# Expert stage: the convolution's scaled copies and halo on ScalarE instead of GpSimd

## The diff under test

Eight scaled copies a turn and the halo copy go to ScalarE (`scaled`, `halo`), `tap` gets one buffer for each half and tap, and GpSimd keeps six sums (`sum_taps`), the first of each half reading taps 0 and 1. The copies stand at three places of ScalarE's program.

```diff
-        tap = sb("tap", [P, MT])
+        tap = sb("tap", [P, 2, 4, MT])
...
-        tap_ok = cnt("tap_ok", 15, 1)
+        tap_ok = cnt("tap_ok", 9, 1)
+        acc_ok = cnt("acc_ok", 6, 6)
...
-            def convolve(k, c, t, n):
-
-                shifted = xi[:, c, t * B:t * B + MT]
-                ready(tap_ok, tap_ok.at(k, n))
-                pool.tensor_scalar(tap[:] if t else acc[:, c], shifted, taps[:, c, t:t + 1], None,
-                                   ALU.mult).then_inc(tap_ok.sem, 1)
-                if t:
-                    pool.wait_ge(tap_ok.sem, tap_ok.at(k, n + 1))
-                    pool.tensor_tensor(acc[:, c], acc[:, c], tap[:], ALU.add).then_inc(tap_ok.sem, 1)
+            def sum_taps(k, c, t):
+
+                ready(acc_ok, acc_ok.at(k, 3 * c + t - 1))
+                pool.wait_ge(tap_ok.sem, tap_ok.at(k, 4 * c + t + 1))
+                pool.tensor_tensor(acc[:, c], acc[:, c] if t > 1 else tap[:, c, 0], tap[:, c, t],
+                                   ALU.add).then_inc(acc_ok.sem, 1)
...
-                    for c, t, n in (((0, 0, 0), (0, 1, 1)), (), ((0, 2, 3),), ((0, 3, 5),), ((1, 0, 7), (1, 1, 8)),
-                                    ((1, 2, 10),), ((1, 3, 12),), ())[j]:
-                        convolve(k1, c, t, n)
-                    if j == 6:
-                        ready(tap_ok, tap_ok.at(k1, 14))
-                        pool.tensor_copy(xi[:, :, 0:HALO], xi[:, :, MT:MT + HALO]).then_inc(tap_ok.sem, 1)
+                    for c, t in (((0, 1),), ((0, 2),), ((0, 3),), ((1, 1),), ((1, 2),), ((1, 3),), (), ())[j]:
+                        sum_taps(k1, c, t)
...
+            def scaled(k, c, t):
+
+                if c == t == 0:
+                    act.wait_ge(xi_ok.sem, xi_ok.at(k))
+                act.wait_ge(acc_ok.sem, acc_ok.at(k, 3 * c + max(t, 1) - 6))
+                act.activation(tap[:, c, t], xi[:, c, t * B:t * B + MT], ACT.Copy,
+                               scale=taps[:, c, t:t + 1]).then_inc(tap_ok.sem, 1)
+
+            def halo(k):
+                act.wait_ge(tap_ok.sem, tap_ok.at(k, 8))
+                act.activation(xi[:, :, 0:HALO], xi[:, :, MT:MT + HALO], ACT.Copy).then_inc(tap_ok.sem, 1)
...
                 if has_experts(kk):
                     main(k, p, 0)
+                if has_routing(kk):
+                    for t in range(4):
+                        scaled(k1, 0, t)
+                if has_experts(kk):
                     main(k, p, 1)
...
                     weighed_sum(k - 1)
+                if has_routing(kk):
+                    for t in range(2):
+                        scaled(k1, 1, t)
                 if has_experts(kk):
                     main(k, p, 2)
...
                     rows(k - 1)
+                if has_routing(kk):
+                    for t in range(2, 4):
+                        scaled(k1, 1, t)
+                    halo(k1)
                 if has_experts(kk):
                     main(k, p, 5)
```

More of the change, by code:

```diff
@@ L312, in _ @@
             pool.wait_ge(consts, 5)
-            pool.wait_ge(inner_load, 16 * 4)
             hid_ok.give(pool)
-            tap_ok.give(pool)
+            acc_ok.give(pool)
             def ready(c, value):
@@ L372, in body @@
                     if j == 0:
-                        ready(xi_ok, xi_ok.at(k1))
                         ready(xc_ok, xc_ok.at(k1, 0))
-                    for c, t, n in (((0, 0, 0), (0, 1, 1)), (), ((0, 2, 3),), ((0, 3, 5),), ((1, 0, 7), (1, 1, 8)),
-                                    ((1, 2, 10),), ((1, 3, 12),), ())[j]:
-                        convolve(k1, c, t, n)
-                    if j == 6:
-                        ready(tap_ok, tap_ok.at(k1, 14))
-                        pool.tensor_copy(xi[:, :, 0:HALO], xi[:, :, MT:MT + HALO]).then_inc(tap_ok.sem, 1)
+                    for c, t in (((0, 1),), ((0, 2),), ((0, 3),), ((1, 1),), ((1, 2),), ((1, 3),), (), ())[j]:
+                        sum_taps(k1, c, t)
             turns(pool, body)
@@ L548, in _ @@
             xc_ok.give(act)
+            tap_ok.give(act)
+            act.wait_ge(inner_load, 16 * 4)
+            act.wait_ge(consts, 5)
             gr_ok.give(act)
@@ L564, in rows @@
                 act.activation(gr[:].rearrange("p q d -> p (q d)"), one[:], ACT.Copy).then_inc(gr_ok.sem, 1)
+            def scaled(k, c, t):
[7 more added lines that the diff above has]
+                act.activation(xi[:, :, 0:HALO], xi[:, :, MT:MT + HALO], ACT.Copy).then_inc(tap_ok.sem, 1)
             def convolved(k, p, c):
-                act.wait_ge(tap_ok.sem, tap_ok.at(k, 7 * (c + 1)))
+                act.wait_ge(acc_ok.sem, acc_ok.at(k, 3 * (c + 1)))
                 if c == 0:
@@ L624, in body @@
                     if has_routing(kk):
-                        act.wait_ge(tap_ok.sem, tap_ok.at(k1, 15))
+                        act.wait_ge(tap_ok.sem, tap_ok.at(k1, 9))
                     act.activation(xi[:, :, HALO:], pair[:], ACT.Copy).then_inc(xi_ok.sem, 1)
```

## What the kernel has to compute

```python
x_branch, gate = (proj[..., :D_INNER], proj[..., D_INNER:])
xc = jax.lax.conv_general_dilated(jnp.swapaxes(x_branch, 1, 2), conv_w, (1,), [(D_CONV - 1, 0)],
                                  dimension_numbers=('NCH', 'OIH', 'NCH'), feature_group_count=D_INNER)
xc = xc + conv_b[None, :, None]
xc = xc * jax.nn.sigmoid(xc)
...
h = jax.nn.silu(g) * u
yo = jnp.einsum('tei,ehi->teh', h, down_w)
routed = jnp.einsum('te,teh->th', combine, yo)
```

## Where the time went without the edit

| | |
|---|---|
| time, median of 3 (lowest to highest) | 1880.28 us (1877.54 to 1883.88) |
| profiled execution, its time and its span | 1878.02 us, 1876.2 us |
| first and last weighting of experts' rows on GpSimd (L328) | start at 49.3 and 706.0 us |
| stretch 150 to 500 us: TensorE, VectorE, ScalarE, GpSimd busy | 299.04, 278.76, 147.83, 299.34 us of 350 |
| the same stretch: granted TensorE clock | 0.95 |
| three successive starts of the copy into `xi` (L626) | 341.28, 383.29, 426.03 us |
| SiLU of one expert pair on ScalarE (L555, 128x512) | mean 596 ns |
| the halo copy on GpSimd (L380, 128x192, x16) | 31.0 us |

### Profiler output for the unedited kernel

The page is one execution under the profiler, slowest core; times in us unless marked ns, Lnnn a source line. Parts: engine busy times, 40 slices in busy tenths (PEclk is TensorE's granted clock), DMA queues, the critical chain, the costliest instruction groups (busy, mean ns, idle before and its releaser), DMA issues. The chain is left out here.

```text
span 1876.2 us, 33368 instructions
## 1 busy us (share of the span) xinstructions
PE 1525.7 (81%) x10392; PEld 918.8 (49%) x10392; DVE 1470.8 (78%) x2711; ACT 1090.5 (58%) x1772; POOL 1303.3 (69%) x868
## 2 busy tenths in 40 slices
PE   3888888788888885888888888888888478787866
PEld 1444444444444443555555555555545256565652
DVE  3777787877777755888888888888888567878767
ACT  1344444344444444788788888888788355555534
POOL 5888888888788865788887887878878434333300
PEclk8999999999999996887888878888788688998978
DMA  4465555566655448555555555555555321212002
GB/s 135 114 204 155 152 162 158 154 170 174 181 189 173 147 147 208 139 138 144 141 141 141 141 141 150 137 139 147 143 149 138 98 69 45 67 45 67 2 1 90
DMA packets 275110, 245.50 MB, mean 131 GB/s; under 512 B 22832, under 2 KB 245040, under 8 KB 274992
## 3 DMA queue, kind: packets, MB, share of 16 engines
q1 hardware_dynamic: 274992, 244.05, 46.7%
HBM read 159.56 MB, written 84.41 MB: 130 GB/s over the span
## 5 line engine op out<-in xcount | busy, mean ns | idle before, releaser
L973 POOL TENSOR_TENSOR s_z<-s_a,s_dtb 128x1024 f32<-128x1024 f32 x256 | 596.5, 2372 | 9.0 <-DMA s_dtb<-dt 9.0
L998 PE MATMUL s_U<-s_dtx,s_bd 32*128 32x256 f32 x2048 | 334.6, 450 | 102.7 <-DVE s_h L1164 71.1
L1149 DVE TENSOR_TENSOR s_a<-s_h,s_dA 128x512 f32<-128x512 f32 x512 | 327.0, 679 | 33.7 <-ACT s_dA L1088 33.1
L998 PEld LDWEIGHTS s_U<-s_dtx,s_bd 32*128 32x128 f32 x2048 | 199.3, 208 | 209.4 <-DVE s_h L1164 121.2
L1164 DVE TENSOR_TENSOR s_h<-s_a,s_U 128x512 f32<-128x512 f32 x460 | 293.4, 678 | 0.0
L1088 ACT ACTIVATE s_dA<-s_z 128x512 f32<-128x512 f32 x512 | 286.3, 592 | 11.7 <-DVE s_a L1149 5.9
L1080 ACT ACTIVATE s_z<-s_z 128x1024 f32<-128x1024 f32 x256 | 267.0, 1043 | 5.8 <-POOL s_z L973 5.8
L555 ACT ACTIVATE m_sl<-m_gu 128x512 f32<-128x512 f32 x144 | 85.8, 596 | 305.5 <-PE m_gu L394 305.2
L328 POOL TENSOR_TENSOR m_hid<-m_hb,m_cb 128x512 f32<-128x512 f32 x128 | 173.7, 1357 | 86.2 <-DVE m_hb L663 81.6
L1042 PE MATMUL s_Y<-s_h,s_cd 128*32 128x256 f32 x2048 | 187.7, 531 | 0.2 <-DVE s_h L1164 0.2
L663 DVE TENSOR_TENSOR m_hb<-m_sl,m_gu 128x512 f32<-128x512 f32 x128 | 87.8, 686 | 97.9 <-ACT m_sl L555 93.3
(11 more groups left out here) (180 smaller groups left out, 2672.7 us busy)
## 6 DMA issues: line engine op xcount, KB each, us to landing
m_cb<-cs SPq DMA_DIRECT2D x64, 512.0 KB, 8.5
bcd<-m_bcd SPq DMA_DIRECT2D x32, 1024.0 KB, 10.5
s_dtb<-dt SPq DMA_DIRECT2D x256, 128.0 KB, 2.9
s_dtx<-dtx SPq DMA_DIRECT2D x128, 128.0 KB, 3.0
s_bd<-bcd SPq DMA_DIRECT2D x128, 128.0 KB, 3.1
s_cd<-bcd SPq DMA_DIRECT2D x256, 64.0 KB, 2.8
G<-m_G SPq DMA_DIRECT2D x16, 512.0 KB, 3.0
xc<-m_xc SPq DMA_DIRECT2D x16, 512.0 KB, 10.7
```

Of the source, the lines that this page charges most:

```text
L973: pool.tensor_tensor(z[:, t % ZR].rearrange("p (n d) -> p n d", n=4), a16[:], dtb[:, j % RING, t % 4].unsqueeze(1).broadcast_to([P, 4, DI] ...
L998: mm = pe.matmul(U[:, t % 2, n // 2, n % 2 * DI:(n % 2 + 1) * DI], bd[r, s, q, n % 2 * P:(n % 2 + 1) * P], dtx[r, s, q], start=True, stop= ...
L1149: v.tensor_tensor(a[:, at], h[:, (t - 1) % HR, at], dA[:, at], ALU.mult).then_inc(v_ok.sem, 1)
```

## Expected

TensorE, busy some 37 of about 42 us a turn, was taken to wait for VectorE, slowed by GpSimd. 35 us over 14 turns plus 4 at the first chunk: 1880.3 - 39 = 1841 us, range 1815 to 1870.

## On the chip

Faster: a run takes 1.7% less time than it did.

The kernel takes 1849.36 us in the median (1846.92 to 1851.27), against 1880.61 us for the kernel before in the same session: the ratio is 0.9832, 95% interval 0.9812 to 0.9851, a gain of 31 us. The profiled execution has a span of 1845.1 us, against 1876.2.

A forecast was written before the change was run, and what follows sets the result against it.

The forecast's parts named there:

- TensorE waits for VectorE's norms and routing, and hardly for GpSimd.: Expert turns: TensorE waits for VectorE 3.8 us a turn for norms, 1.7 for routing; the copies' own time is not directly on the path.
- VectorE seems to stand still while GpSimd runs.: Beside GpSimd's instructions: a 128x128 norm took 1.36 us and ended with the sum that had started beside it.
- VectorE loses 5 to 6 us a turn in the stretch that TensorE waits for, and about half comes back: 2.5 us a turn, 35 us.: Over 14 full turns: 2.5 us a turn back, against 5.5 TensorE could give; weightings and sums still fill two thirds.
- The first chunk returns about 4 us.: First turn, held up by the first chunk's serial convolution: sums fed by ScalarE should return about 4 us.
- ScalarE has room for 5.1 us a turn.: ScalarE gains eight copies of about 0.6 us and the halo, mostly where it idles for TensorE, 20 us a turn.
- The way named for a slower end: Sums fall on norms as before; copies ahead of expert 5 delay its SiLU by 1 us a turn: 1896 us, slower 0.07.

## Looking back

### Why the prediction was right in its direction and 8 us too low

The forecast was 1841 us, and 1849.4 us was measured. The mechanism holds in outline: TensorE, the busiest engine of the expert stage, waits in each turn for VectorE's routing and norms, and VectorE is slowed by what GpSimd runs beside it. The main cause of the gain is that GpSimd's eight one-input copies no longer run beside VectorE's norms and routing: they had held VectorE for 2.4 us a turn, 1.4 of it on the norms, and none runs there after the change. TensorE's wait for the norms shrank, and with it the stretch at the lower clock that followed this wait. With the copies put back on GpSimd as extra work that nobody waits for, the kernel took 1879.4 us, as before the change (1880.4 in that session); with powers of 6 elements, beside which no VectorE instruction was held, filling GpSimd nearly as long, it took 1851.9 us.

- **"TensorE waits for VectorE's norms and routing, and hardly for GpSimd."** Right. The wait for the norms fell from 46.1 to 9.9 us between 150 and 650 us. That the wait for the routing would rise, from 20.5 to 37.1 us, was not foreseen.
- **"VectorE seems to stand still while GpSimd runs."** Here the prediction failed. It read the rule off a norm beside a sum and carried it over to the copies. A two-input sum or weighting held 54 of 65 one-input VectorE instructions beside it (made them over 0.25 us longer than their shortest), and 68 of 72 with two inputs in SBUF that started during it; none of 51 that read PSUM was held. A one-input copy hardly touches those with two inputs in SBUF (2 of 28) and holds half of the one-input ones (50 of 104), which costs them 0.24 us each (25.4 us over 104) in place of 0.69 (44.7 over 65). The routing is mostly two-input, so it gained little from the copies' going.
- **"VectorE loses 5 to 6 us a turn in the stretch that TensorE waits for, and about half comes back: 2.5 us a turn, 35 us."** This term was mis-sized: a turn fell from 42.24 to 40.95 us, 1.29 us, over 14 turns 18 us. Both of its factors were off. From the tanh (the start of the routing) to the last norm VectorE's instructions were 9.6 us a turn longer than their shortest, not 5 to 6, and only 0.4 of that came back: the norms won 1.5 and the routing lost 1.1. The six sums stayed, and with the copies gone they stand shoulder to shoulder with the weightings, each holding one of the routing's short instructions. In means of 13 turns, from the tanh to the router's weights VectorE took 18.52 us in place of 17.20, and from there to the last norm 6.01 in place of 7.06. In the whole turn the excess on VectorE's instructions, the time above their shortest, fell by only 0.8 us, from 10.1 to 9.3. With the sums as one-input instructions of the same size it was 6.3 us and the kernel took 1822.2 us; without them 4.6 us and 1789.9 us.
- **"The first chunk returns about 4 us."** Right in kind: 5.2 us.
- **Missing from the sum:** the last turn with a convolution, 6.3 us. No norms follow there, GpSimd's own queue comes last, and ScalarE waited 9.2 us for the last sum. With the powers as added load 5.4 of these 6.3 us were lost again, so this part is the length of GpSimd's program and not contention.
- **"ScalarE has room for 5.1 us a turn."** Right: it is busy 5.2 us a turn more (321.91 against 248.45 us over 14 turns). The way named for a slower end, that the copies ahead of expert 5 hold its SiLU back, did not occur: in nearly every turn VectorE took that product about 3 us after the SiLU had ended. Its other half was right: sums and weightings hold the norms as before, 1.95 us a turn after 2.01.

The full turns brought 17 us less than forecast; the last turn (6.3 us), the start (1.2 more) and the later stages (1.5) made up for 9 of them, and 8 us are left. That the forecast came this near is in part luck: a term that it did not have, the last turn, cancelled over a third of its error in the loop.

The Trainium skill, in "SBUF — State Buffer", section "SBUF: two separate sides", says that VectorE and GpSimd share a port pair as an exclusive lock: a VectorE instruction in a two-port mode, or with two SBUF inputs against a GpSimd instruction that reads SBUF, and the GpSimd instruction shut each other out for the whole instruction. By that rule a copy, which reads SBUF too, and a sum would hold two-input instructions alike. For two-input GpSimd instructions the traces agree (68 of 72 with two SBUF inputs held, none of 51 that read PSUM; a 0.17 us link took 1.2 us and ended with the sum). For one-input copies they differ: 2 of 28 VectorE instructions with two SBUF inputs were held, and the change from two-input to one-input instructions alone gave 1.85 us a turn. The measurement decides.

The turn fell by 1.29 us and the excess on VectorE by 0.8, because a part of the gain came by way of TensorE's clock. In means of 13 turns, the way from the tanh to the last norm came out 0.27 us longer (1.32 lost in the routing, 1.05 won at the norms), and the way from there to the next tanh took 16.50 us in place of 18.16 (together 1.39 us in these 13 turns). In that second stretch TensorE hardly idles (0.35 us before, 0.50 after); its granted clock was 0.88 before and 0.99 after. Its busy time times the grant is 15.7 and 15.9 us, the same work, so the 1.66 us are the clock's. Just ahead of that stretch, between the router's weights and the last norm, TensorE had idled 3.9 us a turn and idles 1.0 now. The idle moved ahead of the router's weights (1.7 to 3.0 us), and the low clock moved with it (from 0.97 to 0.66 between the weights and the last norm, where VectorE is the later one). With the copies put back as extra work both parts returned: the norms took 6.99 us, 0.97 more than after the change, and the stretch behind them 17.55, 1.05 more, at a grant of 0.92. How much of the gain would be left at a steady clock stays open; no run held the clock.

### What to carry to other kernels

Before pricing what an engine is relieved of, look at what its neighbour does beside each kind of its instructions: sort the neighbour's durations by what ran beside them, and price only the kind that is moved. In this kernel, where VectorE is the one waited for, GpSimd's two-input instructions over 128x512 elements were the dear ones, and it mattered more which VectorE instructions they fell on than how busy GpSimd was. Look also at where TensorE's idle time lands: behind 3.85 us of idle the grant was 0.71. A stage's first and last turns have bounds of their own and want terms of their own in the sum.

### What the runs showed of the hardware

That GpSimd's busy time says little about what it costs VectorE was not expected: 193 us of powers on 128x6 elements cost 2.5 us, and 209 us of copies cost 30 us.

The second is TensorE's clock. The windows of one turn, from the tanh to the router's weights, to the last norm, two stretches behind it (busy time of the engines, then the granted clock, DMA share, GB/s); first the kernel before, then after:

```profile
349.70:366.82 17.12, 15.61 (x53) 8.65 (x51) 15.48 (x41) 10.22 (x14) 15.93 (x18) 1.00 0.37 139
366.82:373.90 7.08, 3.17 (x10) 1.36 (x10) 6.84 (x10) 2.71 (x4) 6.72 (x5) 0.98 0.11 34
373.90:379.20 5.30, 4.74 (x11) 2.44 (x12) 3.35 (x6) 1.09 (x2) 5.21 (x4) 0.71 0.70 170
379.20:391.72 12.52, 12.52 (x42) 6.95 (x43) 8.18 (x15) 3.82 (x7) 8.17 (x6) 1.00 1.06 291
```

```profile
334.93:353.58 18.65, 15.61 (x53) 8.73 (x51) 16.69 (x41) 13.01 (x19) 13.07 (x15) 0.98 0.46 172
353.58:359.60 6.02, 5.82 (x10) 2.29 (x10) 5.79 (x10) 2.83 (x4) 2.52 (x2) 0.51 0.02 5
359.60:364.90 5.30, 4.89 (x15) 2.30 (x15) 4.56 (x6) 1.69 (x3) 2.93 (x2) 1.00 0.71 162
364.90:375.98 11.08, 11.08 (x39) 6.24 (x39) 6.32 (x14) 5.53 (x9) 4.47 (x3) 1.00 1.06 267
```

Before, TensorE idled 3.85 us for the norms, and in the stretch behind them it was granted 0.71, so in part 1.2 in place of 2.4 GHz; there it is TensorE that VectorE waits for. After, it idles 3.24 us for the router's weights, and the stretch at 1.2 GHz (0.51) lies between the weights and the norms, where VectorE is the later one anyway; behind the norms the grant is 1.00. From the last norm to the next tanh a turn takes 16.50 us in place of 18.16 (means of 13 turns). All six kernels agree on the stretch from the last norm to the next tanh: it took 16.4 to 18.2 us at grants from 1.00 down to 0.88, and TensorE's busy time times the grant is 15.7 to 15.9 us in each. So here a low clock costs time in proportion, and between the weights and the last norm, where another engine is late, it cost nothing that the traces show.
